# A sort that scatters from its own places, other lot counts per stage, and one dot of the last layer taken from a table

**Trace summary.** How to read it: one execution, slowest core, us unless ns; L and a number is a source line. 1 busy time by engine, 2 the same in 40 slices (tenths; PEclk the granted TensorE clock), 3 DMA queues, 4 the chain that set the end, 5 groups by cost and what they waited for, 6 DMA issues and landing times. The chain is left out here.

```text
span 4996.5 us, 67579 instructions
## 1 busy us (share of the span) xinstructions
PE 2650.8 (53%) x17918; PEld 2224.5 (45%) x17919; DVE 3664.6 (73%) x6443; ACT 1688.8 (34%) x5068; POOL 3383.5 (68%) x3350
## 2 busy tenths in 40 slices
PE   5566694455555554558533554655534445545543
PEld 1344594345444543445522554544533344535532
DVE  6656553377777776453666899999985899999997
ACT  0266300011111111000003546556551456566463
POOL 4677377677777775556537777777745777777771
PEclk7766697566666666769765555655555555556555
DMA  3600396577777775500022222222203222222210
GB/s 48 151 1 1 117 194 120 166 213 212 226 219 212 215 212 169 147 4 2 5 50 56 53 49 48 53 53 44 49 12 72 49 53 46 52 52 53 49 35 16
DMA packets 481637, 446.98 MB, mean 89 GB/s; under 512 B 124026, under 2 KB 428477, under 8 KB 480972
## 3 DMA queue, kind: packets, MB, share of 16 engines
q1 hardware_dynamic: 226522, 202.24, 15.6%
q0 software_dynamic: 116768, 136.51, 12.2%
q10 hardware_dynamic: 138066, 104.78, 8.3%
HBM read 306.93 MB, written 136.34 MB: 89 GB/s over the span
## 5 line engine op out<-in xcount | busy, mean ns | idle before, releaser
L2415 POOL DMA_INDIRECT tg<-tab_d,tail_ids x1632 | 1696.0, 1039 | 531.6 <-issue 496.3
L2448 PE MATMUL acc<-msg,sum_hot 128*96 128x65 f32 x3264 | 547.0, 366 | 801.8 <-ACT msg L2522 653.9
L1596 POOL DMA_INDIRECT xg<-tab_d,src_i x784 | 768.6, 980 | 245.7 <-issue 237.4
L2448 PEld LDWEIGHTS acc<-msg,sum_hot 128*96 128x96 f32 x3264 | 529.5, 279 | 818.1 <-issue 818.1
L2440 PE MATMUL hr<-near_table,near_hot 128*128 x4896 | 635.5, 275 | 328.3 <-ACT pr L2495 235.6
L2440 PEld LDWEIGHTS hr<-near_table,near_hot 128*128 128x128 f16 x4896 | 504.4, 109 | 460.7 <-issue 355.7
L477 POOL DMA_INDIRECT sorted_edges_d<-place_batch x322 | 324.3, 1007 | 220.4 <-issue 90.7
L2495 ACT ACTIVATE pr<-hr 128x396 f32<-128x396 f32 x576 | 272.4, 481 | 426.3 <-PE hr L2440 424.1
L2509 ACT ACTIVATE msg<-tg,coef_b 128x64 f32<-128x64 f32 x1632 | 398.4, 335 | 2.6 <-DVEq L2929 2.6
L1610 PE MATMUL hq<-ex,sameU 128*128 128x128 f32 x1568 | 272.8, 354 | 215.8 <-DVEq L1714 185.2
L2746 DVE TENSOR_REDUCE scal<-prod 128x17 f32<-128x1088 f32 x288 | 370.4, 1286 | 9.8
(11 more groups left out here) (507 smaller groups left out, 5627.0 us busy)
## 6 DMA issues: line engine op xcount, KB each, us to landing
spread_d<-zeros ACTq DMA_DIRECT2D x56, 896.0 KB
ex<-spread_d SPq DMA_DIRECT2D x112, 448.0 KB, 5.7
msg_d<-back ACTq DMA_DIRECT2D x112, 448.0 KB
near_hot<-head_row_d SPq DMA_DIRECT2D x96, 408.0 KB
tg<-tab_d,tail_ids POOLq DMA_INDIRECT x1632, 2.5
idsU<-dst_short_d SPq DMA_DIRECT2D x112, 224.0 KB, 6.7
pairs_d<-pair_m SPq DMA_DIRECT2D x3, 4800.0 KB
pair_m<-pairs_d SPq DMA_DIRECT2D x3, 4800.0 KB, 20.1
```

What stands on the lines that cost most here:

```text
L1596: l.eng.indirect_dma_start(xg[j.c % ROWS][:, half * H + k, :], None, K.tab1, bass.IndirectOffsetOnAxis(ap=src_i[:, t:t + 1], axis=0)).then ...
L2415: e.indirect_dma_start(tg[:, u % TAILS * GQ + k, :], None, K.tab3, bass.IndirectOffsetOnAxis(ap=K.tail_ids[:, u * GQ + k:u * GQ + k + 1], ...
L2448: ins = e.matmul(sums[:, bass.ds(at[k], D + 1)], sum_hot[u % 2][:, k, :], msg[u % QN][:, k, :], start=False, stop=False, skip_group_check= ...
```

**Old kernel.**

| what | value |
|---|---|
| median of three runs | 5027.29 us |
| profiled execution, its span | 4998.49 us, 4996.5 us |
| busy VectorE, GpSimd, TensorE | 3664.6, 3383.5, 2650.8 us |
| hop stage: last scatter starts; GpSimd's gap to the next stage | 869.2 us; 9.59 us |
| one scatter, and the gap after it | 0.96 us, 0.30 us |
| pairs stage: last scatter starts; VectorE in the next stage from | 532.6 us; 578.1 us |
| sort: 56 widenings on GpSimd; one reduce on VectorE | 51.7 us; 0.64 us |
| layer 3, from one near comparison of a step to that of the next | 3419.6 to 3510.5 us |
| there: last coefficient begins; last copy from the table ends | 3449.3 us; 3453.6 us |
| there: gathers of hop 0 end, its last coefficients end | 3676.8 us, about 3721 us |

**Reference program.**

```python
x = _layernorm(x + L0(x, edges, 4))        # four hops: x = segment_sum(w * x[src], dst)
x = _layernorm(x + L1(x, src, dst, ...))   # a gate for each edge, sum and max by dst
x = _layernorm(x + L2(x, edges, ...))      # three graph convolutions
x = _layernorm(x + L3(x, relation_emb, edges, edge_type))

# L3, two hops of _agg; head = src, tail = dst, kind = edge_type - 1 (32 kinds)
h, t, r = e[head], e[tail], relation_emb[kind]
ricci = l2_normalize(t + r)
hh = expmap0(h); ht = expmap(t, hh); hr = expmap(r, hh)
res = logmap(project(mobius_add(ht, hr)), hh) + ricci * 1e-07
sums = zeros.at[head].add(relu(res)); e = l2_normalize(sums / counts)
```

**Change tried.** The sort: VectorE does the widening, on pairs of equal 16-bit words; it turns the places into integers after each four picks, and GpSimd scatters three lots (42 columns) from them at once. A fourth lot goes straight from the places at the start of the tables, and three more follow there. The lots of the later stages are shifted: 20 with the pairs (18 before), 12 in the hops (15), 3 in the first convolution (4), 1 in the dense part after it (2), 5 in the second convolution (6). The paced scatters may run `ahead` of their pace.

Layer 3: TensorE takes the dot of every node with each of the 32 kinds when the near table is built, and the table carries them: 67 + 32 + 66 = 165 columns. A kind's row adds -1e30 in every column but its own, so a maximum over the 32 columns gives head with kind. One product of 17 tiles by 64 and its reduce, for each quarter, go; two reduces of 34 tiles by 32 for each step come. The near mask is compared with a pair of lane numbers in PSUM in place of a scalar operand. The sums are made in place in the table rows (`pr`), the scaled tails stay in `tg`, and the sum mask comes after two of the three sums.

```diff
-HELD = (3, 33)
-HELD_BUILD = 18
-HOP_LOTS = (21, 15)
+HELD = (7, 32)
+HELD_BUILD = 20
+HOP_LOTS = (27, 12)
+SORT_LOTS, DIRECT = 3, 4
 # sort, VectorE
+            def widen(s, n):
+                v.tensor_tensor(spread[s][:, :, :].rearrange("p b (k two) -> p b k two", two=2),
+                                digits[:, bass.ds(n, G)].rearrange("p (k two) -> p k two", two=2).unsqueeze(1).to_broadcast([TWIN, SB, G // 2, 2]),
+                                eye[:, :, :].unsqueeze(2).to_broadcast([TWIN, SB, G // 2, 2]), ALU.mult).then_inc(spread_made, 1)
+            def turned(first):
+                at = bass.ds(first, SLOTS * G)
+                v.tensor_scalar(place_i[:, at], place[:, at], -OWN, None, ALU.add).then_inc(placed, 1)
...
 # sort, GpSimd
+            e.wait_ge(placed, 1)
+            e.sem_inc(l.sink, 1)
+            for n in range(SORT_LOTS):
+                place_direct(l, K, n, code[:, n * BATCH:(n + 1) * BATCH])
 # tables, GpSimd
-            place_batches(l, K, 0, 3)
+            place_direct(l, K, SORT_LOTS, K.next_code)
+            place_batches(l, K, DIRECT, 3)
 # the pace of scatters
-            if pace is not None and done and done % stored == 0:
-                l.eng.wait_ge(pace, done // stored)
+            if pace is not None and done % stored == 0 and done // stored > ahead:
+                l.eng.wait_ge(pace, done // stored - ahead)
...
+def place_direct(l, K, n, codes):
+    for k in range(BATCH):
+        at = n * BATCH + k
+        l.eng.indirect_dma_start(K.sorted_edges[:, :], bass.IndirectOffsetOnAxis(ap=K.place_i[:, at:at + 1], axis=0),
+                                 codes[:, k:k + 1], None).then_inc(K.sent[n % 2], 16)
 # layer 3
-PW3 = 2 * RW
+PG = D + 3 + NK
+PW3 = PG + RW
 # near mask
-            v.tensor_scalar(hot, hot, K.lane_id[:, 0:1], None, ALU.is_equal).then_inc(near_made, 1)
+            pairs = hot.rearrange("p t (w two) -> p (t w) two", two=2)
+            v.tensor_tensor(pairs, pairs, lanes.unsqueeze(1).to_broadcast([P, GQ * P // 2, 2]), ALU.is_equal).then_inc(near_made, 1)
 # gather_up
+            tt_(p_, p_, kA[s][:, t].unsqueeze(2).to_broadcast([P, GQ, D]), MUL)
+            v.wait_ge(tails_scaled, u + 1)
+            tt_(p_, p_, tg[:, tails(u), 0:D], ADD)
+            if u >= 2: v.wait_ge(added, u - 1)
             v.tensor_tensor(sum_hot[u % 2][:, :, :], ...)
-            tt_(p_, p_, kA...); tt_(out, out, p_, ADD)
...
-            v.tensor_tensor(out, out, r_, ADD).then_inc(summed, 1)
+            v.tensor_tensor(p_, p_, r_, ADD).then_inc(summed, 1)
 # head with kind
-            dot(dPR, head, kind, range(QN), taken=True)
+            for half in range(2):
+                at = slice(half * 2 * GQ, (half + 1) * 2 * GQ)
+                v.wait_ge(near_taken, (now + half * 2 + 2) * FILLS)
+                v.tensor_reduce(sc[:, dPR, at], G_[:, at, :], AX.X, MAX).then_inc(l.sem, l.add(1))
+                mark()
 # table building: transposes, dots with the kinds, wider casts
+            for b in range(lots[n].start, lots[n].stop):
+                ins = e.matmul(dots[:, b, :], turned[:, b * BN:(b + 1) * BN], kinds_turned, start=True, stop=True)
...
+            tt(ptab[:, :, D + 3:PG], dots, wide(i, NK), ALU.mult)
 # ScalarE, scaled in place
-                ins = a.activation(msg[u % QN][:, k, 0:D], tg[:, tails(u).start + k, 0:D], ACT.Copy, scale=...)
+                row = tg[:, tails(u).start + k, 0:D]
+                ins = a.activation(row, row, ACT.Copy, scale=kB[s][:, t.start + k:t.start + k + 1])
```

More of the change, by code:

```diff
@@ L317, in sort_places @@
         pp = [st.enter_context(nc.psum_tensor(fresh(f"placeps{s}"), [P, 512], F32)) for s in range(SLOTS)]
-        cleared, loaded, marked, hots, counted, summed, based, offset, spread_made, ranked, picked, coded, stored = (
-            sem(n) for n in ("cleared", "loaded", "marked", "hots", "counted", "summed", "based", "offset", "spread_made", "ranked", "picked", "coded", "stored"))
+        cleared, loaded, marked, hots, counted, summed, based, offset, spread_made, ranked, picked, coded, stored, placed = (
+            sem(n) for n in ("cleared", "loaded", "marked", "hots", "counted", "summed", "based", "offset", "spread_made", "ranked", "picked", "coded", "stored", "placed"))
         half = T // 2
@@ L349, in vector @@
             v.memset(digits[:, :], 0.0).then_inc(l.sem, l.add(1))
-            v.tensor_tensor(eye[:, :], K.ident[0:TWIN, 0:SB], K.ident[0:TWIN, TWIN - SB:TWIN], ALU.add).then_inc(l.sem, l.add(1))
+            for two in range(2):
+                v.tensor_tensor(eye[:, :, two], K.ident[0:TWIN, 0:SB], K.ident[0:TWIN, TWIN - SB:TWIN], ALU.add).then_inc(l.sem, l.add(1))
             v.tensor_copy(code[:, :], K.src_col[:, :]).then_inc(l.sem, l.add(1))
@@ L383, in choose @@
                 v.tensor_reduce(place[:, bass.ds(n, G)], pp[s][:, 0:G * SB].rearrange("p (b k) -> p k b", k=G), AX.X, ALU.max).then_inc(picked, 1)
-            with l.loop(STEPS // SLOTS) as i:
+            def widen(s, n):
[5 more added lines that the diff above has]
+                v.tensor_scalar(place_i[:, at], place[:, at], -OWN, None, ALU.add).then_inc(placed, 1)
+            v.wait_ge(offset, 2)
+            for s in range(SLOTS):
+                widen(s, s * G)
+            with l.loop(STEPS // SLOTS - 1) as i:
                 for s in range(SLOTS):
@@ L387, in vector @@
                     choose(s, i * (SLOTS * G) + s * G)
+                    widen(s, i * (SLOTS * G) + (s + SLOTS) * G)
+                v.wait_ge(picked, i * SLOTS + SLOTS)
+                turned(i * (SLOTS * G))
+            for s in range(SLOTS):
+                v.wait_ge(ranked, STEPS - SLOTS + s + 1)
+                choose(s, (STEPS - SLOTS + s) * G)
             v.wait_ge(picked, STEPS)
-            v.tensor_scalar(place_i[:, :], place[:, :], -OWN, None, ALU.add).then_inc(picked, 1)
+            turned((STEPS - SLOTS) * G)
             v.wait_ge(loaded, 48)
@@ L399, in gpsimd @@
             e.memset(ids[0:1, 0:1], -1).then_inc(cleared, 1)
-            e.wait_ge(offset, 2)
+            e.wait_ge(coded, 1)
             e.sem_inc(l.sink, 1)
[L403 to L412, removed]
+            e.wait_ge(placed, 1)
+            e.sem_inc(l.sink, 1)
+            for n in range(SORT_LOTS):
+                place_direct(l, K, n, code[:, n * BATCH:(n + 1) * BATCH])
         def scalar(l):
@@ L456, in loads_until, with place_batches @@
 def loads_until(n):
-    return sum(1 for m in range(n % 2, n + 1, 2) if not HELD[0] <= m < HELD[0] + HELD[1])
-def place_batches(l, K, first, count, pace=None, stored=BATCH, held=None):
+    return sum(1 for m in range(n % 2, n + 1, 2) if m >= DIRECT and not HELD[0] <= m < HELD[0] + HELD[1])
+def place_batches(l, K, first, count, pace=None, stored=BATCH, held=None, ahead=0):
     done = 0
@@ L543, in keep_early @@
     K.place_i = tables.enter_context(nc.sbuf_tensor(fresh("place_i"), [P, T], I32, side="right"))
+    K.next_code = tables.enter_context(nc.sbuf_tensor(fresh("next_code"), [P, BATCH], I32, side="right"))
     K.same_node = tables.enter_context(nc.sbuf_tensor(fresh("same_node"), [P, T], BF16, side="right"))
@@ L634, in sync @@
             e.wait_ge(K.sorted_out, 32)
-            queue_batches(l, K, 0, 3)
+            queue_batches(l, K, DIRECT, 3)
         def scalar(l):
@@ L1014, in gpsimd @@
             def gpsimd(l):
-                place_batches(l, self.K, *batches, full, -(-BATCH * batches[1] // len(spans)))
+                place_batches(l, self.K, *batches, full, -(-BATCH * batches[1] // len(spans)), ahead=2 if each == 2 else 4)
             drive(nc, "agg", dict(sync=sync, gpsimd=gpsimd, tensor=tensor, vector=vector))
@@ L1114, in gpsimd @@
             def gpsimd(l):
-                place_batches(l, self.K, first_lot, lots, full, 6, (held, held_in))
+                place_batches(l, self.K, first_lot, lots, full, 6, (held, held_in), ahead=1)
             def scalar(l):
@@ L1869, in gpsimd @@
         def gpsimd(l):
-            place_batches(l, K, 36, 2)
+            place_batches(l, K, 39, 2)
         def sync(l):
-            queue_batches(l, K, 36, 2)
+            queue_batches(l, K, 39, 2)
             pairs.load(l, LOADS // 2, LOADS)
@@ L1973, in vector @@
                 v.wait_ge(l.sem, l.done())
-            dense(nc, K, [first, beside], room, vector, batches=(42, 2))
-        conv(B1, B2, B2, broad, (44, 6), beside_second)
+            dense(nc, K, [first, beside], room, vector, batches=(44, 1))
+        conv(B1, B2, B2, broad, (45, 5), beside_second)
         with ExitStack() as late:
@@ L2346, in edge_loop3 @@
     tg = sb("tg3", [P, TAILS * GQ, RW], F32)
-    prod = two("prod3", [P, GQ, D], F32)
-    msg = [sb(f"msg3{q}", [P, GQ, D + 1], F32) for q in range(QN)]
+    prod = sb("prod3", [P, GQ, D], F32)
     sc = sb("scal", [P, 30, M], F32)
@@ L2357, in edge_loop3 @@
     part_of = lambda x, at, w: x[0:BN, at:at + SB * w].rearrange("p (b f) -> p b f", f=w)
```

(80 more changed lines are left out.)

37 lines of the change are left out of this document (15 added, 22 removed).

**Predicted.** GpSimd's scatters were taken to bound the kernel between layers, VectorE and GpSimd level in layer 3. Hops -53, first and last convolution -10 each, pairs 0, sort and tables +5, layer 3 -96: -164 us, 4863 us; range 4805 to 4930.

**Outcome.** Run time went down by 1.4%.

The kernel took 4952.19 us (median of four runs, 4943.29 to 4958.25) where the kernel before took 5024.92 in the runs beside it: the ratio is 0.9855, with a 95% interval of 0.9837 to 0.9872. That is 72.7 us, or 1.45%, faster; the forecast was 164 us. The times and the profile of after come from one chip, the profile of before and the experiments from others, on which the kernel before takes 4995 to 4999 us. So small differences between the two traces are read from the experiments' traces where there is a choice.

What follows compares the result with a forecast made beforehand.

Steps and rivals of the forecast that it cites:

- The gathers fall towards 0.98 us: Layer 3: the near comparison that also reads PSUM leaves GpSimd alone, so gathers fall from 1.04 towards 0.98 us.
- Both engines need 87 us a step: Layer 3: VectorE and GpSimd, level at about 91 us a step before, both then need about 87 us.
- 96 us for layer 3: Layer 3: 48 us saved a hop, with longer table building counted and waits for gathers gone: -96 us.
- the forecast wait for the last copies: Layer 3: the second reduce needs the near table's last copies, so 4 of the 8 us saved a step stays.
- four comparisons dearer by 0.42 us: Layer 3: the near comparison rises from 0.83 to about 1.25 us, by the rate of the 3200-element one.
- the waits for gathers: Layer 3: VectorE's waits for gathers were taken as gone in the 48 us saved a hop.
- The 10 us of longer table building in each hop: Layer 3: table building takes 10 us longer per hop, counted within the 48 us saved a hop.
- The hop stage gives 53 us: Four-hop stage of layer 0: 12 lots for 15, 42 scatters of 1.26 us fewer, the excess of its wait: -53 us.
- the first and the last convolution 10 each: First convolution: one lot less and an earlier pace, -10 us; last: same lots, but scatters may go ahead, -10 us.
- a handover of about 10 us: Between the layers: a plain handover takes about 10 us; only VectorE's idle time beyond it counted as excess.
- The sort and the tables give 5 us back: Sort: reduce and widening on one engine, 0.64 + about 0.35 us for a 0.92 us turn; tables begin later: +5 us.
- The strongest way to be slower: Layer 3: comparison at 2.6 us, wider rows stall VectorE 8 us a step; net 168 us more, 5127 us; slower 0.03.

**Why the prediction was wrong: GpSimd's gathers hardly became shorter.**

The main cause: in layer 3, VectorE and GpSimd both needed 91 us a step before. The change took VectorE's need to 87.2 us, but GpSimd's row of gathers only to 90.4, and so the gathers alone set the step now. There are 68 in a step, one after the other, each 1.029 us with 0.30 us behind it; before they took 1.039 us. Their whole busy time fell from 1696.0 to 1678.6 us, 17 us, and layer 3 became shorter by 16 us in the trace. The 112 us that VectorE had less to do went into waits: for gathers 107.6 us where it had been 47.4, for copies from the near table 99.0 us where it had been 23.8.

Two runs show that it is the gathers. With 13 of 17 of them in most quarters, the kernel after fell to 0.9682 of the time before, from 0.9855, and VectorE's waits for gathers from 107.6 to 28.2 us; the same cut in the kernel before gave only 5 us. And with two more dots left out, 495 us less for VectorE, the kernel after came to 0.9673 only, with a step of about 88 us, which is 68 gathers of 0.997 us and their gaps.

Step by step:

- **The gathers fall towards 0.98 us, because the new near comparison leaves GpSimd alone: this step failed, by its size.** They fell to 1.029 us, so 0.01 us each where the forecast needed 0.06, which is 98 us over 1632 gathers. The old comparison couldn't give that: it runs for 77 us in all, and the 118 gathers of before that ran beside it at all lie above 0.94 us by 20 us together. The kind of effect was right: the gathers beside it for most of their time took 1.10 us in the mean (23 of them), and those beside the new one 0.94 (30). With the old comparison put back, 0.83 us and not 1.28, the gathers took 1.033 us and layer 3 was 7 us longer than with the new one on that chip. In the trace of after the long gathers are those beside other work of VectorE: 1.66 us in the mean beside the sum of two parts of the table rows (`pr<-pr`), 1.35 beside the first product of each dot pair (`prod<-pr,tg`), 1.04 beside the reduces of products. (Counted are gathers of which more than 0.6 us of the first 0.94 ran beside one such operation.) No run leaves one of these out alone; that two dots less took 32 ns off a gather bears it out for the products and reduces together. The Trainium skill, "GPSIMD Engine Reference", § 1. Specifications, has the engine's SBUF interfaces shared with VectorE, with contention from instructions that run in a 2-port perf mode or have two SBUF inputs. The trace agrees in part: beside the sum with both operands in SBUF a gather took 1.66 us and beside the product with one in PSUM 0.94, but beside the addition of the tails (`pr<-pr,tg`), with both in SBUF, also 0.94.
- **Both engines need 87 us a step, so 96 us for layer 3: half of it held.** VectorE's half came out: with fewer gathers, so that VectorE sets the pace, a step took 87.2 us, with the forecast wait for the last copies in it (3.05 us for 4 in the step shown). In part this was luck. The forecast's terms are 91 us less 8, 4 that stay, and four comparisons dearer by 0.42 us, together 88.7; the last term was not added. Another that was left out made up for most of it: VectorE's wait for TensorE's additions ahead of the sum mask, 31.3 us before and 3.3 in that run, 1.2 us a step. GpSimd needed 90.4 us, and the slower engine sets the step. Nor did the waits for gathers go, as forecast: they more than doubled. The 10 us of longer table building in each hop came as 4 in the first and none between the hops. Layer 3 put alone into the kernel before gave 21.8 us where 96 were forecast.
- **The hop stage gives 53 us, the first and the last convolution 10 each: right in kind, too small for two.** With the chips of the experiments, the hop stage lost 62 us, where VectorE's wait at its end fell from 63.5 to 1.9 us; the first convolution 19 us, its wait from 21.6 to 1.8; the last one 10 us. Three lots less, and scatters that may run ahead of their pace, took the whole excess away, and not only down to a handover of about 10 us as the forecast counted. The second convolution, which the forecast didn't count, lost 9 us in the same way: VectorE's wait at its end fell from 10.2 to 1.5 us.
- **The sort and the tables give 5 us back: too small.** The sort became 18.6 us longer, the tables 0.4 us shorter. VectorE's part was right: widening took 0.39 us for the 0.35 forecast, a turn 0.86 us, and the sort's last store was issued at 116.8 us as against 116.4 before. What the sum left out is that the sort's end now waits until GpSimd's scatters have landed, behind that store of 392 KB. With the store moved into the table stage the tables began 10.7 us earlier, which shows it; and before, with the same store but no scatters there, they began 2 us after its issue. The Trainium skill, "Perfetto Trace Analysis", § DMA Instruction — SWDGE (GPSIMD), says that such an instruction ends in the profile when its last descriptor is written, not when its data has moved. The trace of after agrees: the last scatter ends at 121.3 us and the stage 19.6 us later.

The errors ahead of layer 3 cancel in part: 62, 19, 9 and 10 us less and 18 more make 82 on the chips of the experiments, against 68 forecast. So there these parts didn't make the forecast too large; layer 3 did, which was put at 96 us and gave about 20 (16 in the traces, 21.8 when it was changed alone). The strongest way to be slower, a comparison at 2.6 us and stalls for wider table rows, did not come: the comparison took 1.28 us.

One thing stays open: on the chip where the change was timed and profiled the hop stage took 263.6 us, and 239.4 on that of an experiment with the same code there. The kernel before was not traced on the first chip. If layer 3 gave about 20 of the 72.7 us there too, some 53 are left for all the rest, 15 less than forecast; that is an estimate, and why the first chip gave less is not known.

**What to carry to other kernels.**

Where two engines run level, work taken from one is worth no more than what the other then has to spare; so ask of the other what its time is made of, and believe in its getting faster only from rows that show the same instruction with and without the suspected neighbour. Leaving out part of one engine's work, in the kernel before and in the kernel after, tells in two runs whether that engine is the limit: with fewer gathers, here, 5 us before and some 87 after. The whole busy time of a suspected neighbour is a figure to hold a forecast against: here the comparison ran for 77 us, and 98 us were expected from taking it out of the way. A scatter's duration on GpSimd isn't its landing, so a stage that ends with scatters can pay for a transfer that stands ahead of them: here 10.7 us for a store.

**What the runs showed of the hardware that was not expected.**

A gather of 128 rows kept GpSimd for 0.94 us at the least, with 0.30 us to the next, whatever VectorE did. Beside VectorE's work its mean was 1.03 us, and with 495 us of products and reduces left out it was still 0.997 us. The comparison of 2176 elements with an operand in PSUM, 1.28 us, left the gathers beside it at 0.94 us, and the one with a scalar, 0.83 us, had them at 1.10; over all gathers that is only 1029 against 1033 ns. Two operands in SBUF did not decide it: beside the sum of 1088 elements of two parts of `pr` a gather took 1.66 us in the mean, and before the change beside that of `msg` and `pr` 1.60, but beside the sum of `pr` and `tg` 0.94. A store of 392 KB landed in 16.7 to 21.2 us at the end of the sort and in 43.1 us at the start of the tables, beside the clearing writes there.
